# The mixer's loop with intermediate products in PSUM and the scan weights copied on the scalar engine

## The chip, the cores and the metric

The kernel runs on one core of a Trainium2 chip. The metric is the time of one execution on the device, in microseconds (us), as the median of several runs. The profile is of one execution of its own.

The engines are TensorE (PE, matrix products and transposes; PEld is its load of the stationary operand), VectorE (DVE), ScalarE (ACT), GpSimd (POOL), and SyncE (SP), whose queue issues the DMAs. They run in parallel and wait for each other by semaphores.

## The reference, cut to what matters

A block of three layers on 2 x 128 tokens of width 1024, all in fp32: cross attention, a state space mixer, and a mixture of experts. Only the mixer is changed:

```python
proj = layernorm(x) @ in_proj_w.T                    # gate 4096, x 4096, B 128, C 128, dt 64
gate, hBC, dt = split(proj)
hBC = silu(causal_conv(hBC, conv_w, 4 taps) + conv_b)
dt = softplus(dt + dt_bias); A = -exp(A_log)          # 64 heads of 64 channels
L = exp(segsum(A * dt))                               # 128 x 128 for each head, lower triangle
y = ((C @ B.T) * L) @ (x * dt) + D * x                # per head
yg = y * silu(gate)
out = norm_w * (yg * rsqrt(mean(yg * yg) + 1e-5)) @ out_proj_w.T
```

## The kernel before

The blocks run one after the other: attention, layernorm, `mixer_head_block` (B, C, dt and the vectors), `mixer_block`, layernorm, router, experts. `mixer_block` has 32 steps; step i makes 128 of the 4096 channels, that is two heads (j), for both batches (b). The two batches lie side by side: 256 columns (TOK).

Each fp32 product is made of three: an operand is split in a high part (a copy rounded to fp32r, `w_hi`) and a low part (the difference, `w_lo`), and hi x hi, lo x hi and hi x lo are added up. So each weight tile is loaded in rows, turned on VectorE (L1275, `m.wt`), copied to its high part on ScalarE (L1220) and subtracted for its low part on VectorE (x rows, L1280) or GpSimd (gate rows, L1187). The tiles of `out_proj` are columns, turned by TensorE in two halves through the bank SBK (L1372), high part on ScalarE (L1224), low part on VectorE (L1286).

A step in TensorE's order: turn x (L1388, into YBK), scan (L1393 and L1394: the strictly later triangle times the scan weights `atri_hi`, `atri_lo` into SBK, which gives the logarithms of L), project the gate (24 products into GBK), turn the first half of the columns, project the x of the next step (into XBK), turn the second half, the products with the heads (L1408, into YBK), and the sums of the step before into banks 0 to 3 (12 products of 512 columns, at L70 to L72 as the projections).

The other engines beside it: GpSimd makes the scan weights (L1182: the triangle `tri` times a column of A dt, once for the high and once for the low part), the product of the exponentials with C B (L1194, `m.mt`), and y times gate, its square and the sum of squares (L1201 to L1203). ScalarE makes the exponentials (L1239), the tanh of gate and x (L1241, L1235; silu is made from tanh), the copy of x out of XBK into a padded tile (L1230) and the high parts. VectorE makes the convolution of four taps for each batch by itself (L1114, then six times L1112), x (L1290), x times dt in two parts (L1303), the gate (L1314), y (L1319), its product with norm_w and gate (L1325, `m.ynw`), and the low part of that (L1330).

Each engine takes its instructions in the order written. Loops are hardware loops (`Fori`) over pairs of steps, with the first or last steps written out. The SP queue issues eight row loads and one column load for each step, behind one semaphore (`turned`). In every engine's order, the weights of later steps are made within the current step, with two slots for most tiles.

Of the kernel before, what the change touches and what calls it, by code (L numbers as in the profile page):

```python
# [21 lines left out]
P = 128  # L22
# [1097 lines left out]
def mixer_block(nc, sem, in_proj, out_proj, t, m):  # L1120

    SBK, YBK, XBK, GBK = t.bank[4], t.bank[5], t.bank[6], t.bank[7]
    rows_loaded = m.rows_loaded
    cols_loaded = [sem(f"mix_cols{s}") for s in range(2)]  # L1130
    turned, hi_rows, lo_x, lo_gate = (sem("mix_" + x) for x in ("turned", "hi", "lox", "logate"))
    cols_turned, hi_cols, lo_cols = (sem("mix_" + x) for x in ("colsturned", "hicols", "locols"))
    x_filled, x_copied, conved, tanh_x, xs_ready = (sem("mix_" + x) for x in ("x", "xcopied", "conved", "tanhx", "xs"))
    xt_filled, xdt_ready, atri_ready, s_filled, exp_done, m_ready = (
        sem("mix_" + x) for x in ("xt", "xdt", "atri", "s", "exp", "m"))
    gate_filled, tanh_g, y_filled, y_ready, ynw_ready, sq_done = (
        sem("mix_" + x) for x in ("gate", "tanhg", "y", "yready", "ynw", "sq"))
    yn_hi, yn_lo, mixed, sum_filled, var_ready, std_ready, rstd_ready = (
        sem("mix_" + x) for x in ("ynhi", "ynlo", "mixed", "sum", "var", "std", "rstd"))
    dchain, pchain = sem("mix_dchain"), sem("mix_pchain")  # L1140
    STEPS = XB
    W = 2
    CREDIT = 4

    with nc.Block() as block:
        @block.sync
        def _(sp):
            def load_rows(i, w, s):
                mixer_load_rows(sp, m, in_proj, i, w, s)

            def load_cols(i, s):
                src = out_proj.rearrange("(h p) i -> p h i", p=P)[:, :, bass.ds(i * P, P)]
                sp.dma_start(m.nat_c[:, s, :].rearrange("p (h i) -> p h i", h=KD), src).then_inc(cols_loaded[s], 16)

            def step(i, u):


                sp.wait_ge(turned, 2 * i + 7)
                load_rows(i + 2, 1, u)
                load_cols(i, u)  # L1160
                load_rows(i + 3, 0, 1 - u)

            sp.wait_ge(turned, CREDIT + 1)
            load_rows(2, 0, 0)
            with sp.Fori(0, STEPS // W - 2) as r:
                for u in range(W):
                    step(r * W + u, u)
            step(STEPS - 4, 0)
            for i in range(STEPS - 3, STEPS):
                sp.wait_ge(turned, min(2 * i + 7, 2 * STEPS + CREDIT))  # L1170
                if i + 2 < STEPS:
                    load_rows(i + 2, 1, i % W)
                load_cols(i, i % W)

        @block.gpsimd
        def _(pool):
            def scan_weights(i):

                tri = bc(bc(t.tri[:, :].rearrange("p (x y l) -> p x y l", x=1, y=1), 1, BATCH), 2, 2)
                for dst, src in ((m.atri_hi, m.a_hi[:, :, :].bitcast(F32)), (m.atri_lo, m.a_lo[:, :, :])):  # L1180
                    col = bc(src[:, :, bass.ds(i * 2, 2)].rearrange("p b (j l) -> p b j l", l=1), 3, SEQ)
                    ins = pool.tensor_tensor(dst[:, :].rearrange("p (b j l) -> p b j l", b=BATCH, j=2), tri, col, ALU.mult)  # L1182
                ins.then_inc(atri_ready, 1)

            def split_gate(i, s):
                pool.wait_ge(hi_rows, 2 * i + 2)
                pool.tensor_tensor(m.w_lo[:, s, 1, :], m.wt[:, 1, :], m.w_hi[:, s, 1, :].bitcast(F32),  # L1187
                                   ALU.subtract).then_inc(lo_gate, 1)

            def step(i, u, last=False):  # L1190
# [5 lines left out]
                if not last:  # L1196
                    scan_weights(i + 1)
                    split_gate(i + 1, 1 - u)
                pool.wait_ge(y_ready, i + 1)
                c = Chain(pool, pchain, 2 * i)  # L1200
# [4 lines left out]
            pool.sem_inc(sq_done, 1)  # L1205
            pool.sem_inc(lo_gate, 1)
            scan_weights(0)
            split_gate(0, 0)
            with pool.Fori(0, STEPS // W - 1) as r:
                for u in range(W):  # L1210
                    step(r * W + u, u)
            for i in range(STEPS - W, STEPS):
                step(i, i % W, i == STEPS - 1)

        @block.scalar
        def _(act):
            def hi(i, w, s):

                act.wait_ge(turned, 2 * i + (w + 1 + CREDIT))
                act.activation(m.w_hi[:, s, w, :], m.wt[:, w, :], ACT.Copy).then_inc(hi_rows, 1)  # L1220

            def hi_half_cols(i, s, half):
                act.wait_ge(cols_turned, 2 * i + (half + 1 + CREDIT))
                act.activation(m.w_hi[:, s, 2, half * HALF:(half + 1) * HALF], SBK[:, :], ACT.Copy).then_inc(hi_cols, 1)  # L1224

            def copy_x(i):

                act.wait_ge(x_filled, i + 1)
                act.wait_ge(conved, i + 1)
                act.activation(m.xpad[:, :, 3:3 + SEQ], XBK[:, 0:TOK].rearrange("p (b s) -> p b s", b=BATCH),  # L1230
                               ACT.Copy).then_inc(x_copied, 1)

            def tanh_of_x(i):
                act.wait_ge(conved, i + 2)
                act.activation(m.th[:, :], m.z[:, :], ACT.Tanh, scale=0.5).then_inc(tanh_x, 1)  # L1235

            def step(i, u, last=False, rows=True):
# [4 lines left out]
                if not last:  # L1242
                    hi(i + 1, 1, 1 - u)
                hi_half_cols(i, u, 0)
                if rows:
                    hi(i + 2, 0, u)
                if not last:
                    copy_x(i + 1)
                hi_half_cols(i, u, 1)
                if not last:  # L1250
                    tanh_of_x(i + 1)
                act.wait_ge(ynw_ready, i + 1)
                act.activation(m.yn_hi[:, u, :], m.ynw[:, :], ACT.Copy).then_inc(yn_hi, 1)

            hi(0, 0, 0)
            hi(0, 1, 0)
            copy_x(0)
            hi(1, 0, 1)
            tanh_of_x(0)
            with act.Fori(0, STEPS // W - 1) as r:  # L1260
                for u in range(W):
                    step(r * W + u, u)
            step(STEPS - 2, 0, rows=False)
            step(STEPS - 1, 1, last=True, rows=False)
# [4 lines left out]
        def _(dve):  # L1269
            def turn_rows(i, w, s, landed):  # L1270

                dve.wait_ge(lo_gate if w else lo_x, i + 1)
                dve.wait_ge(rows_loaded[w][s], landed)

                dve.transpose(m.wt[:, w, :].rearrange("p (k b o) -> p b k o", k=KD, b=4),  # L1275
                              m.nat[:, s, w, :].rearrange("p (b k h) -> p b k h", b=4, k=KD)).then_inc(turned, 1)

            def split_x_rows(i, s):
                dve.wait_ge(hi_rows, 2 * i + 1)
                dve.tensor_tensor(m.w_lo[:, s, 0, :], m.wt[:, 0, :], m.w_hi[:, s, 0, :].bitcast(F32),  # L1280
                                  ALU.subtract).then_inc(lo_x, 1)

            def split_half_cols(i, s, half):
                at = (slice(None), s, 2, slice(half * HALF, (half + 1) * HALF))
                dve.wait_ge(hi_cols, 2 * i + (half + 1))
                dve.tensor_tensor(m.w_lo[at], SBK[:, :], m.w_hi[at].bitcast(F32), ALU.subtract).then_inc(lo_cols, 1)  # L1286

            def make_x(i, s):
                dve.wait_ge(tanh_x, i + 1)
                dve.scalar_tensor_tensor(m.xs[:, s, :], m.th[:, :], 1.0, m.z[:, :], ALU.add,  # L1290
                                         ALU.mult).then_inc(xs_ready, 1)

            def convolve(i):
                dve.wait_ge(x_copied, i + 1)
                conv(dve, dchain, CONV_LINKS * i, t, m, i, conved)

# [770 lines left out]
```

## Time and profile before

| | |
|---|---|
| median of 3 runs | 2112.05 us (2109.77 to 2115.07) |
| the profiled execution | 2117.88 us, its span 2116.2 us |
| TensorE busy | 94% of the span |
| VectorE, ScalarE, GpSimd busy | 63%, 42%, 44% |
| mixer loop, first to last exponential | 837.0 to 1227.5 us |

The span is the time from the first to the last instruction. Busy shares are averages over stages with different limits; the mixer's loop is one stage of about a fifth of the span.

### The profile page before, as it was taken

To read this page: it belongs to the slowest core of one execution; us is meant where nothing else is said; L and a number is where in the kernel's file an instruction comes from. 1 tells how busy PE (TensorE), PEld (TensorE's weight loads), DVE (VectorE), ACT (ScalarE), POOL (GpSimd) and SP (SyncE) were. 2 spreads that over 40 slices of the span, in tenths; PEclk is the share of its full clock that TensorE was granted. 3 is DMA by queue.
4 is the path that set the end of the run, shared out by engine and by line. 5 is a ranking of instruction groups with operands and counts; after the bars stand their busy time and mean duration, and the time that the engine had idled before them with its cause. 6 is when DMAs were issued, how large, how long until landed. Compare 5 with 4: busy or idle time off the path is not lost. (4 is left out here: it accounts for less than half of the span.)

```text
span 2116.2 us, 36981 instructions
## 1 busy us (share of the span) xinstructions
PE 1981.9 (94%) x13432; PEld 1808.8 (85%) x13432; DVE 1327.5 (63%) x2395; ACT 880.8 (42%) x1335; POOL 920.8 (44%) x508
## 2 busy tenths in 40 slices
PE   7999999699999966999999969999999999999998
PEld 6989989588998955888787848999999999999998
DVE  6353353345435345899999956667677667667665
ACT  4343443335334333344433425444444444444443
POOL 0011211011121111666666625666666666666664
PEclk9999999799999977999999978999999999999999
DMA  7311101310111013444444349999999999999990
GB/s 214 96 33 38 51 31 41 100 41 25 36 50 31 31 55 103 120 119 119 123 128 131 95 74 208 211 206 194 186 189 189 198 175 198 196 185 187 190 192 21
DMA packets 335181, 254.23 MB, mean 120 GB/s; under 512 B 52244, under 2 KB 325718, under 8 KB 335032
## 3 DMA queue, kind: packets, MB, share of 16 engines
q1 hardware_dynamic: 335032, 252.25, 57.0%
q8 instruction: 93, 1.52, 0.3%
q14 instruction: 56, 0.46, 0.1%
HBM read 251.14 MB, written 1.05 MB: 119 GB/s over the span
## 5 line engine op out<-in xcount | busy, mean ns | idle before, releaser
L1695 POOL TENSOR_TENSOR f_w_lo<-f_wt,f_w_hi 128x1024 fp32r<-128x1024 f32 x198 | 540.3, 2729 | 310.3 <-ACT f_w_hi L1712 310.2
L70 PE MATMUL bank<-t_xn_hi,f_w_hi 128*128 128x256 f32 x1584 | 443.6, 280 | 2.2 <-DVE f_w_lo L1764 1.7
L72 PE MATMUL bank<-t_xn_hi,f_w_lo 128*128 128x256 f32 x1584 | 443.0, 280 | 0.0
L71 PE MATMUL bank<-t_xn_lo,f_w_hi 128*128 128x256 f32 x1584 | 443.0, 280 | 0.0
L1712 ACT ACTIVATE f_w_hi<-f_wt 128x1024 fp32r<-128x1024 f32 x297 | 314.1, 1058 | 78.1 <-DVE f_wt L1750 77.8
L70 PEld LDWEIGHTS bank<-t_xn_hi,f_w_hi 128*128 128x128 f32 x1584 | 299.3, 189 | 7.1 <-DVE f_w_lo L1764 2.4
L71 PEld LDWEIGHTS bank<-t_xn_lo,f_w_hi 128*128 128x128 f32 x1584 | 299.5, 189 | 3.7
L72 PEld LDWEIGHTS bank<-t_xn_hi,f_w_lo 128*128 128x128 f32 x1584 | 299.3, 189 | 0.0
L1750 DVE STREAM_TRANSPOSE f_wt<-f_nat 128x512 f32<-128x512 f32 x396 | 245.5, 677 | 9.1 <-PEq L1449 9.0
L1770 DVE TENSOR_TENSOR f_sgc<-bank,comb 128x256 f32<-128x256 f32 x99 | 42.0, 424 | 258.3 <-ACT bank L1719 253.4
L328 POOL TENSOR_TENSOR a_w_lo<-a_w_nat,a_w_hi 128x1024 fp32r<-128x1024 f32 x31 | 74.9, 2416 | 253.5 <-ACT a_w_hi L375 253.5
L1719 ACT ACTIVATE bank<-bank 128x256 f32<-128x256 f32 x99 | 36.4, 368 | 332.8 <-PE bank L72 332.8
L70 PE MATMUL bank<-t_xn_hi,m_w_hi 128*128 128x256 f32 (+1 forms) x536 | 155.7, 291 | 1.9 <-DVE m_w_lo L1280 1.9
L71 PE MATMUL bank<-f_w_lo,f_a_hi 128*128 128x512 f32 x396 | 155.4, 392 | 0.0
L70 PE MATMUL bank<-f_w_hi,f_a_hi 128*128 128x512 f32 x396 | 155.1, 392 | 0.0
L72 PE MATMUL bank<-f_w_hi,f_a_lo 128*128 128x512 f32 x396 | 154.2, 389 | 0.0
L71 PE MATMUL bank<-t_xn_lo,m_w_hi 128*128 128x256 f32 (+1 forms) x536 | 152.3, 284 | 0.0
L72 PE MATMUL bank<-t_xn_hi,m_w_lo 128*128 128x256 f32 (+1 forms) x536 | 152.2, 284 | 0.0
L70 PE MATMUL bank<-a_wv_hi,a_ctx_hi 128*128 128x256 f32 x512 | 145.2, 284 | 0.3 <-DVE a_v_lo L547 0.3
L72 PE MATMUL bank<-a_wv_hi,a_ctx_lo 128*128 128x256 f32 x512 | 145.1, 283 | 0.0
L71 PE MATMUL bank<-a_wv_lo,a_ctx_hi 128*128 128x256 f32 x512 | 145.0, 283 | 0.0
L316 POOL TENSOR_TENSOR a_wk_lo<-a_kv_nat,a_wk_hi 128x512 fp32r<-128x512 f32 x16 | 20.9, 1304 | 278.3 <-ACT a_wk_hi L359 278.1
(288 smaller groups left out, 4860.6 us busy)
## 6 DMA issues: line engine op xcount, KB each, us to landing
f_nat<-in_L_ffn_w SPq DMA_DIRECT2D x352, 256.0 KB, 6.9
m_nat<-in_L_attn_in_proj_w SPq DMA_DIRECT2D x256, 128.0 KB, 3.2
f_nat_c<-in_L_ffn_w SPq DMA_DIRECT2D x64, 512.0 KB, 11.5
a_w_nat<-in_L_xattn_Wo SPq DMA_DIRECT2D x32, 512.0 KB, 3.3
m_nat_c<-in_L_attn_out_proj_w SPq DMA_DIRECT2D x32, 512.0 KB, 5.0
f_nat_c<-in_L_ffn_w SPq DMA_DIRECT2D x32, 384.0 KB, 8.4
f_nat<-in_L_ffn_shared_w SPq DMA_DIRECT2D x44, 256.0 KB, 9.8
a_p<-in_L_xattn_Wq SPq DMA_DIRECT2D x16, 512.0 KB, 5.6
```

What stands on the lines that cost most here:

```text
L70: pe.matmul(out, sh, mh, start=first and i == 0, stop=False)
L71: pe.matmul(out, sh, ml, start=False, stop=False)
L72: mm = pe.matmul(out, sl, mh, start=False, stop=last and i == n - 1)
L316: pool.tensor_tensor(a.wk_lo[:, :, :], a.kv_nat[:, 0, :, :], a.wk_hi[:, :, :].bitcast(F32), ALU.subtract).then_inc(wk_lo, 1)
L328: pool.tensor_tensor(wo_split(u, False), a.w_nat[:, :], wo_split(u, True).bitcast(F32), ALU.subtract).then_inc(wo_lo, 1)
L1695: pool.tensor_tensor(f.w_lo[:, at.par, w, :], f.wt[:, at.par, w, :], f.w_hi[:, at.par, w, :].bitcast(F32), ALU.subtract).then_inc(lo_done, 1)
L1712: act.activation(f.w_hi[:, at.par, w, :], f.wt[:, at.par, w, :], ACT.Copy).then_inc(hi_done, 1)
L1719: act.activation(silu_of(at), GBK[at.par][:, 0:TOK], ACT.Silu).then_inc(silu_done, 1)
L1750: ins = dve.transpose(to[:, 2 * e:2 * e + 2], f.nat[:, at.slot, n:n + 2, :].rearrange("p c (k h) -> p c k h", k=KD))
L1770: dve.tensor_tensor(f.sgc[:, at.par, :], silu_of(at), share, ALU.mult).then_inc(weighted, 1)
```

## The change

The order of the step and the place of several products change:

- Scan weights: eight copies on ScalarE of the 128x128 triangle, each scaled by a column of A dt (4 for the high part, 4 for the low part), in place of two products on GpSimd.
- The convolution reads x from XBK. ScalarE makes the tap of the current token with the bias, VectorE the three others, each for both batches at once. The padded tile is not used here any longer.
- Three intermediate products lie in the second half of a PSUM bank: the tanh of x (TANH_X in XBK), y (YV in YBK), y times gate (YG in GBK).
- norm_w is applied in ScalarE's copy (high part) and in VectorE's subtraction (low part). The square is made on ScalarE; GpSimd only adds.
- TensorE projects the next x before the first half of the columns is turned, and the gate after it. The orders of ScalarE and VectorE are changed too.
- All loops of the block are written out. The semaphore `turned` becomes one for x and one for the gate, and the loads are asked for earlier.

The diff, cut to its core (lines taken away are those of the functions above; `high_x`, `high_gate`, `high_cols`, `turn_x`, `turn_gate`, `split_x`, `split_cols`, `weigh` and `mix_heads` issue the same instructions as before under new names):

```diff
+    TANH_X, YV, YG = XBK[:, TOK:2 * TOK], YBK[:, TOK:2 * TOK], GBK[:, TOK:2 * TOK]
...
         @block.sync
+            def load_x(i):
+                if i < STEPS:
+                    sp.wait_ge(turned_x, i - 1)
+                    mixer_load_rows(sp, m, in_proj, i, 0, i % 2)
+            def load_gate(i):
+                if i < STEPS:
+                    sp.wait_ge(turned_gate, i - 1)
+                    mixer_load_rows(sp, m, in_proj, i, 1, i % 2)
+            def load_cols(i):
+                if i < STEPS:
+                    if i >= 2:
+                        sp.wait_ge(cols_turned, 2 * i - 2)
...
+            load_cols(0)
+            load_x(2)
+            load_gate(2)
+            load_cols(1)
+            load_x(3)
+            for i in range(STEPS):
+                load_gate(i + 3)
+                load_x(i + 4)
+                load_cols(i + 2)
...
         @block.gpsimd
-                    ins = pool.tensor_tensor(dst[:, :].rearrange("p (b j l) -> p b j l", b=BATCH, j=2), tri, col, ALU.mult)
...
-                c.link(pool.tensor_tensor(m.yg[:, :], m.y[:, :], m.sg[:, :], ALU.mult))
-                c.link(pool.tensor_tensor(m.yg[:, :], m.yg[:, :], m.yg[:, :], ALU.mult))
-                pool.tensor_tensor(m.sumsq[:, :], m.sumsq[:, :], m.yg[:, :], ALU.add).then_inc(sq_done, 1)
...
+            def add_squares(i):
+                pool.wait_ge(squared, i + 1)
+                if i:
+                    pool.wait_ge(sq_added, i)
+                pool.tensor_tensor(m.sumsq[:, :], m.sumsq[:, :], m.sq[:, :], ALU.add).then_inc(sq_added, 1)
+            split_gate(0)
+            for i in range(STEPS):
+                weigh(i)
+                if i + 1 < STEPS:
+                    split_gate(i + 1)
+                add_squares(i)
...
         @block.scalar
+            def scan_weights(i):
+                if i:
+                    act.wait_ge(s_filled, i)
+                for dst, src in ((m.atri_hi, m.a_hi[:, :, :].bitcast(F32)), (m.atri_lo, m.a_lo[:, :, :])):
+                    for b in range(BATCH):
+                        for j in range(2):
+                            at = (2 * b + j) * SEQ
+                            ins = act.activation(dst[:, at:at + SEQ], t.tri[:, :], ACT.Copy,
+                                                 scale=src[:, b, 2 * i + j:2 * i + j + 1])
+                ins.then_inc(atri_ready, 1)
...
+            def first_tap(i):
                 act.wait_ge(x_filled, i + 1)
+                act.activation(m.z[:, :], XBK[:, 0:TOK], ACT.Identity, bias=m.convb[:, i:i + 1],
+                               scale=m.convw[:, i, 3:4]).then_inc(tapped, 1)
             def tanh_of_x(i):
+                act.wait_ge(conved, 3 * i + 3)
+                act.activation(TANH_X, m.z[:, :], ACT.Tanh, scale=0.5).then_inc(tanh_x, 1)
+            def step(i):
                 act.wait_ge(s_filled, i + 1)
                 act.activation(m.e[:, :], SBK[:, :], ACT.Exp).then_inc(exp_done, 1)
+                if i + 1 < STEPS:
+                    high_gate(i + 1)
+                if i + 2 < STEPS:
+                    high_x(i + 2)
+                if i + 1 < STEPS:
+                    first_tap(i + 1)
+                high_cols(i, 0)
+                if i + 1 < STEPS:
+                    tanh_of_x(i + 1)
+                    scan_weights(i + 1)
                 act.wait_ge(gate_filled, i + 1)
                 act.activation(m.thg[:, :], GBK[:, 0:TOK], ACT.Tanh, scale=0.5).then_inc(tanh_g, 1)
+                high_cols(i, 1)
+                act.wait_ge(yg_ready, i + 1)
+                if i:
+                    act.wait_ge(sq_added, i)
+                act.activation(m.sq[:, :], YG, ACT.Square).then_inc(squared, 1)
+                if i >= 2:
+                    act.wait_ge(mixed, i - 1)
+                act.activation(m.yn_hi[:, i % 2, :], YG, ACT.Copy, scale=m.normw[:, i:i + 1]).then_inc(yn_hi, 1)
+            scan_weights(0)
+            high_x(0)
+            high_gate(0)
+            first_tap(0)
+            high_x(1)
             tanh_of_x(0)
...
         @block.vector
+            def convolve(i):
+                dve.wait_ge(tapped, i + 1)
+                for late in range(1, 4):
+                    if late > 1:
+                        dve.wait_ge(conved, 3 * i + late - 1)
+                    z = by_batch(m.z[:, :])[:, :, late:]
+                    dve.scalar_tensor_tensor(z, by_batch(XBK[:, 0:TOK])[:, :, 0:SEQ - late], m.convw[:, i, 3 - late:4 - late], z,
+                                             ALU.mult, ALU.add).then_inc(conved, 1)
             def make_x(i):
                 dve.wait_ge(tanh_x, i + 1)
+                dve.scalar_tensor_tensor(m.xs[:, i % 2, :], TANH_X, 1.0, m.z[:, :], ALU.add, ALU.mult).then_inc(xs_ready, 1)
+            def step(i):
...
+                if i + 1 < STEPS:
+                    turn_gate(i + 1)
+                if i + 2 < STEPS:
+                    turn_x(i + 2)
+                if i + 1 < STEPS:
+                    convolve(i + 1)
+                split_cols(i, 0)
+                if i + 1 < STEPS:
+                    make_x(i + 1)
+                if i + 2 < STEPS:
+                    split_x(i + 2)
                 dve.wait_ge(tanh_g, i + 1)
+                dve.scalar_tensor_tensor(m.sg[:, :], m.thg[:, :], 1.0, GBK[:, 0:TOK], ALU.add, ALU.mult).then_inc(sg_ready, 1)
                 dve.wait_ge(y_filled, i + 1)
+                dve.scalar_tensor_tensor(YV, m.xs[:, i % 2, :], m.dcol[:, i:i + 1], YBK[:, 0:TOK], ALU.mult,
                                          ALU.add).then_inc(y_ready, 1)
                 dve.wait_ge(y_ready, i + 1)
+                dve.wait_ge(sg_ready, i + 1)
+                dve.tensor_tensor(YG, YV, m.sg[:, :], ALU.mult).then_inc(yg_ready, 1)
+                split_cols(i, 1)
                 dve.wait_ge(yn_hi, i + 1)
+                dve.scalar_tensor_tensor(m.yn_lo[:, i % 2, :], YG, m.normw[:, i:i + 1], m.yn_hi[:, i % 2, :].bitcast(F32),
+                                         ALU.mult, ALU.subtract).then_inc(yn_lo, 1)
...
         @block.tensor
+            def project_gate(i):
+                pe.wait_ge(lo_gate, i + 1)
+                if i:
+                    pe.wait_ge(yn_lo, i)
+                project(pe, t, m, GBK[:, 0:TOK], 1, i % 2).then_inc(gate_filled, 1)
...
+            project_x(0)
+            for i in range(STEPS):
+                turn_x(i)
+                scan(i)
+                if i + 1 < STEPS:
+                    project_x(i + 1)
+                turn_cols(i, 0)
+                project_gate(i)
+                turn_cols(i, 1)
+                mix_heads(i)
+                if i:
+                    sum_products(i - 1)
+            sum_products(STEPS - 1)
```

## Rows read from the trace of the kernel before

**Rows 1.** The exponentials' tile: duration ns min/median/max, first and last start us.
```profile
L1239 ACT ACTIVATE m_e<-bank x32: 578/584/602, 837.0 to 1227.5; 128x512 f32<-128x512 f32 x32
```

**Rows 2.** One steady step by windows: length, then busy us (xcount) PE, PEld, DVE, ACT, POOL, PEclk, DMA share, GB/s.
```profile
1002.92:1015.58 12.66, 11.57 (x84) 10.15 (x82) 11.73 (x21) 5.09 (x10) 7.99 (x8) 1.00 0.46 124
```

**Rows 3.** The waits of the mixer's loop, 850 to 1230 us: total, times, longest.
```profile
PEld bank L1388 <- DVE m_xs L1290: 22.3, 30, 0.9
```

**Rows 4.** TensorE in the timeline of one step: start us, us.
```profile
1006.61 0.66 PE L1372 MATMUL bank<-t_ident,m_nat_c 128*128 128x128 f32 x4 [0.64 <-DVE m_w_lo L1286]
...
1007.91 0.48 PE L70 MATMUL bank<-m_w_hi,m_yn_hi 128*128 128x512 f32 x1
...
1011.25 0.44 PE L1388 MATMUL bank<-t_ident,m_xs 128*128 128x128 f32 x2 [0.29 <-DVE m_xs L1290]
...
1011.85 0.50 PE L1393 MATMUL bank<-m_atri_hi,t_after 128*128 128x512 f32 x1 [0.16 <-DVE m_w_lo L1286]
...
1012.42 0.28 PE L70 MATMUL bank<-t_xn_hi,m_w_hi 128*128 128x256 f32 x1
...
1015.22 0.60 PE L1372 MATMUL bank<-t_ident,m_nat_c 128*128 128x128 f32 x4
...
1015.58 0.37 PE L70 MATMUL bank<-t_xn_hi,m_w_hi 128*128 128x256 f32 x1
```

**Rows 5.** VectorE, ScalarE and GpSimd in the timeline of the same step.
```profile
1011.72 1.03 DVE L1325 SCALAR_TENSOR_TENSOR m_ynw<-m_y,m_normw,m_sg 128x256 f32<-128x256 f32 x1
...
1012.79 0.42 ACT L1253 ACTIVATE m_yn_hi<-m_ynw 128x256 fp32r<-128x256 f32 x1 [2.63 <-DVE m_ynw L1325]
...
1013.79 1.29 POOL L1194 TENSOR_TENSOR m_mt<-m_e,m_gm 128x512 f32<-128x512 f32 x1 [1.31 <-ACT m_e L1239]
...
1013.82 1.55 DVE L1330 TENSOR_TENSOR m_yn_lo<-m_ynw,m_yn_hi 128x256 fp32r<-128x256 f32 x1
...
1015.29 0.47 DVE L1303 TENSOR_TENSOR m_xdt<-bank,m_dth 128x128 f32<-128x128 f32 x2
...
1015.68 2.35 DVE L1275 STREAM_TRANSPOSE m_wt<-m_nat 128x1024 f32<-128x1024 f32 x2
```

**Rows 6.** Line 1330, the low part: duration ns min/median/max.
```profile
L1330 DVE TENSOR_TENSOR m_yn_lo<-m_ynw,m_yn_hi x32: 410/1526/1546, 850.8 to 1235.3; 128x256 fp32r<-128x256 f32 x32
```

**Rows 7.** VectorE's groups by line and form, whole span: busy us, mean ns.
```profile
L1286 DVE TENSOR_TENSOR m_w_lo<-bank,m_w_hi 128x512 fp32r<-128x512 f32 x64 | 43.8, 684 | 8.2 <-ACT m_w_hi L1224 8.2
...
L1280 DVE TENSOR_TENSOR m_w_lo<-m_wt,m_w_hi 128x1024 fp32r<-128x1024 f32 x32 | 38.8, 1212 | 4.9 <-ACT m_w_hi L1220 4.9
...
L1319 DVE SCALAR_TENSOR_TENSOR m_y<-m_xs,m_dcol,bank 128x256 f32<-128x256 f32 x32 | 15.0, 468 | 1.6 <-PE bank L1408 1.6
...
L1314 DVE SCALAR_TENSOR_TENSOR m_sg<-m_thg,bank 128x256 f32<-128x256 f32 x32 | 12.1, 379 | 4.0 <-ACT m_thg L1241 4.0
...
L1775 DVE TENSOR_TENSOR bank<-bank,f_sgc 128x256 f32<-128x256 f32 x99 | 39.8, 402 | 4.0 <-PE bank L72 4.0
```

**Rows 8.** ScalarE's groups by line and form, whole span: busy us, mean ns.
```profile
L1220 ACT ACTIVATE m_w_hi<-m_wt 128x1024 fp32r<-128x1024 f32 x64 | 67.6, 1056 | 31.1 <-DVE m_wt L1275 31.0
...
L1224 ACT ACTIVATE m_w_hi<-bank 128x512 fp32r<-128x512 f32 x64 | 37.7, 589 | 8.8 <-PE bank L1372 8.4
...
L1241 ACT ACTIVATE m_thg<-bank 128x256 f32<-128x256 f32 x32 | 12.3, 384 | 58.2 <-PE bank L72 58.2
...
L987 ACT ACTIVATE m_e_dt<-m_nabs 128x128 f32<-128x128 f32 x1 | 0.3, 309 | 1.0 <-DVE m_nabs L1027 1.0
...
L1235 ACT ACT_TABLE_LOAD x1 | 1.3, 1283 | 0.0
...
L128 ACT ACTIVATE t_std<-t_meanvar,t_eps 128x1 f32<-128x1 f32 x4 | 1.2, 294 | 7.3 <-DVE t_meanvar L109 7.3
...
L438 ACT ACTIVATE a_psum<-t_eps 128x1 f32<-128x1 f32 x1 | 0.2, 203 | 0.0
```

**Rows 9.** The waits from 10 to 790 us, attention: idle time put down to issue.
```profile
PEld bank L784 <- issue: 4.0, 2, 3.8
```

More of the change, by code:

```diff
@@ L1147, in _ @@
         def _(sp):
[L1148 to L1161, printed above, removed]
@@ L1253, in step @@
[L1253 to L1258, printed above, removed]
-            tanh_of_x(0)
[L1260 to L1264, printed above, removed]
+                high_cols(i, 1)
+                act.wait_ge(yg_ready, i + 1)
@@ L1293, in convolve @@
-            def convolve(i):
-                dve.wait_ge(x_copied, i + 1)
-                conv(dve, dchain, CONV_LINKS * i, t, m, i, conved)
-            def step(r, u, last=False, rows=True):
-                i = r * W + u
+            def convolve(i):
[6 more added lines that the diff above has]
+                                             ALU.mult, ALU.add).then_inc(conved, 1)
@@ L1338, in _ @@
-            turn_rows(0, 1, 0, 64)
-            split_x_rows(0, 0)
-            turn_rows(1, 0, 1, 64)
-            split_x_rows(1, 1)
-            convolve(0)
-            make_x(0, 0)
-            with dve.Fori(0, STEPS // W - 1) as r:
-                for u in range(W):
-                    step(r, u)
-            step(STEPS // W - 1, 0, rows=False)
-            step(STEPS // W - 1, 1, last=True, rows=False)
+                dve.scalar_tensor_tensor(m.yn_lo[:, i % 2, :], YG, m.normw[:, i:i + 1], m.yn_hi[:, i % 2, :].bitcast(F32),
+                                         ALU.mult, ALU.subtract).then_inc(yn_lo, 1)
@@ L1350, in _ @@
+            turn_x(0)
+            turn_gate(0)
+            split_x(0)
+            turn_x(1)
+            split_x(1)
+            convolve(0)
+            make_x(0)
+            for i in range(STEPS):
+                step(i)
             dve.wait_ge(sum_filled, 1)
@@ L1374, in turn_half_cols, with turn_x @@
                 mm.then_inc(cols_turned, 1)
[L1376 to L1384 removed]
+            def turn_x(i):
                 pe.wait_ge(xs_ready, i + 1)
+                if i:
+                    pe.wait_ge(yg_ready, i)
@@ L1410, in step, with sum_products @@
                 mm.then_inc(y_filled, 1)
-                if not first:
-                    sum_products(i - 1, 1 - u)
-            pe.sem_inc(cols_turned, CREDIT)
+            def sum_products(i):
+                pe.wait_ge(lo_cols, 2 * i + 2)
+                pe.wait_ge(yn_lo, i + 1)
+                accumulate(pe, t, m, m.yn_hi[:, i % 2, :], m.yn_lo[:, i % 2, :], i % 2, i == STEPS - 1).then_inc(mixed, 1)
             zero_sums(pe, t)
-            project_x(0, 0)
-            step(0, 0, first=True)
-            step(0, 1)
-            with pe.Fori(1, STEPS // W - 1) as r:
-                for u in range(W):
-                    step(r, u)
-            step(STEPS // W - 1, 0)
-            step(STEPS // W - 1, 1, last=True)
-            sum_products(STEPS - 1, 1, last=True)
-            pe.wait_ge(sq_done, STEPS + 1)
+            project_x(0)
+            for i in range(STEPS):
+                turn_x(i)
[6 more added lines that the diff above has]
+                mix_heads(i)
+                if i:
+                    sum_products(i - 1)
+            sum_products(STEPS - 1)
+            pe.wait_ge(sq_added, STEPS)
             for b in range(BATCH):
```

209 lines of the change are left out of this document (70 added, 139 removed).

## The prediction

> **What bounds the kernel now.** I read the exponentials' row first, because one is made per step of the mixer: 32 starts from 837.0 to 1227.5 us, so the loop takes 390.5 us and one step 390.5/31 = 12.60 us [rows 1]. Then the busy time of one steady step: of 12.66 us TensorE is busy 11.57, VectorE 11.73, GpSimd 7.99, ScalarE only 5.09, DMA 0.46, at a granted clock of 1.00 [rows 2]. Two engines are nearly full, so the order of work has to say which one leads. The waits say that it is VectorE: wherever TensorE stood still in a step, what ended it was a VectorE instruction (the transposes of x alone lost 22.3 us on the weight load's side) [rows 3, 4].
>
> TensorE's timeline gives what a step costs it without waits [rows 4]: turning x 0.44 (0.60 less 0.16 of waiting), scan 0.57, one projection 2.80 (1012.42 to 1015.22), four turns of the output columns 0.36, the other four with the head products 1.30, the sums about 2.85 (from 1007.91 to 1011.25, less a wait of 0.29 to 0.73). With two projections: 0.44 + 0.57 + 5.60 + 0.36 + 1.30 + 2.85 = 11.1 us. So at most 1.5 us of a step, 31 x 1.5 = 47 us, can be had from this loop. Attention, router and experts are untouched.
>
> Why VectorE is full is seen in one pair. The low part of the normalised product ran 1013.82 to 1015.37 and GpSimd's product with the exponentials 1013.79 to 1015.08 [rows 5]. The same VectorE instruction takes 0.410 us at its shortest and 1.526 in the median [rows 6], although its shape never changes. Both its inputs are in SBUF. A subtraction of twice its length with one input in PSUM takes 0.684 in the mean [rows 7]. I read this as VectorE held up by GpSimd when it reads two SBUF tiles; L1325 at 1.04 [rows 5] is another.
>
> **The change, part by part.** VectorE per step before: busy 11.73. After, with durations of [rows 5, 7]: two products for the scan input 0.47 and two turned rows 2.35 as before; three taps over both batches, with a PSUM input and a pointer like L1319, 3 x 0.468, and two waits for the tap before (about 0.04 each, the gap from L1325's end at 1012.75 to ScalarE's start at 1012.79), 1.48 together; two column splits 1.37; x from PSUM like L1314 0.38; the x split 1.21; the gate 0.38; y 0.47; its product with the gate 0.40 (L1775 has that form, PSUM in and out); the low part 0.47. Sum 9.0. It is not the full engine any longer. GpSimd loses both scan weights and two of three squares operations; nothing on it is then in time with the x split (below), the one instruction left with two SBUF inputs.
>
> ScalarE gets the eight copies. A 128x128 activation from SBUF is 0.309; a pointer operand adds 0.294 - 0.203 = 0.091 [rows 8], so 0.40 each. Neighbouring activations overlap by about 0.09 (an estimate, after the 0.08 of VectorE in [rows 5]), so they follow at 0.31: 2.48 us for eight. From both sides: 0.22 apart if the pointer were free, 0.40 with no overlap. I take the middle, since the price of the pointer has its own row. The first tap is 0.38 + two pointers = 0.56 in place of the copy of x; a square of 0.38 and a pointer are new. ScalarE per step: about 8.7.
>
> So nobody is full, and the order decides. I lay one step on a clock that starts with the two products (L1303), each start at the later of the engine being free and the input being ready; successive instructions of an engine start some 0.08 before the one ahead has ended [rows 5].
> VectorE: products 0, gate rows 0.40 to 1.61, x rows to 2.75. ScalarE must wait for these: gate high part 1.65 to 2.71 (1.056 each, [rows 8]), x high part 2.79 to 3.85, and only then, though projection x had long been done (about 3.3), the first tap, 3.75 to 4.31. Taps on VectorE 4.35 to 5.82, column split 5.73 to 6.42. ScalarE: tanh of x 5.86 to 6.26, eight copies with starts from 6.17 on, gate tanh 8.65 to 9.03, second column copy to 9.53. The gate's tanh is thus queued behind the eight copies, and VectorE's gate, y and their product behind it: 9.07 to 9.45, to 9.84, 9.88 to 10.25. Then square 10.29 to 10.67, high part 10.58 to 11.05, low part 11.09 to 11.56, and the next step's products at 11.48. GpSimd's split of the gate weights runs 2.75 to 5.15 (a rough length), its sum of squares after 10.67; the x split, 6.63 to 7.84, is clear of both.
> TensorE in the same frame starts 0.48 earlier; it waits for the column split at 6.42, then 0.06 + 1.30 + 2.85 to 10.63 and 11.11 for the next products: 0.4 us of slack. The ring of VectorE and ScalarE sets the step: **11.5 us**.
>
> The reader may check the ring's make-up: from the products to the column split 6.42, the column split and its tanh to the end of the copies 2.3, gate tanh to y times gate 1.6, square and the two parts 1.3, of which the copies are the largest single item.
>
> 31 x (12.60 - 11.48) = 34.7 us less. Before the first and behind the last step I count nothing: the eight copies stand ahead of the first high part, but the convolution there has two batches merged.
>
> Every loop of the block is now written out. In the attention, which is written out too, TensorE has idle time that only instruction issue explains, one stretch near 3.8 us [rows 9]. I take one such stretch, rounded down, +3 us; bounds are nothing and, one per eight steps, 15. SP's queue still issues nine transfers a step in order, now each behind a semaphore of its own: gate rows of step i+3 and x rows of i+4 as soon as VectorE has turned the rows in their slot in step i, columns of i+2 after TensorE's second column turn of step i. Every transfer is asked for at least a step and a half before its use, earlier than the columns are now (for the step after next instead of the next); with a DMA share of 0.46 [rows 2] I cost this at nothing. Were the cover gone, the wait would stand at VectorE's turns, the head of the ring. Net: -31.7 us.
>
> The profiled execution took 2117.88 us (span 2116.2 and 1.7 around it), so it becomes 2086.2; the median of the runs, 2112.05, lies 5.8 lower and becomes **2080.3 us**.
>
> **The rivals.**
> A, the forecast, ring of VectorE and ScalarE at 11.3 to 11.7 us: 2074 to 2087. Chance 0.55.
> B, TensorE becomes the bound: if the copies follow at 0.22, they cost 1.76 and the ring closes at 10.8, below the 11.1 of TensorE. 31 x 1.5 = 47, less 0 to 3 for issue: 2065 to 2068, and to 2058 if turning x costs TensorE only 0.2. For it speaks how little is missing, 0.4 us a step; against it the pointer's row. 0.18.
> C, the copies do not overlap: 0.40 x 8 = 3.2, ring 12.2, 31 x 0.4 = 12: about 2103, 2096 if half overlap. 0.10.
> D, no change: PSUM operands do not free VectorE, because the 1.5 us of L1330 are waits of another kind. Then the low part (+1.1) and the x product (+0.6) stay long and the ring returns to 12.6 or above: 2106 to 2118. Against it: L1286, with one input in PSUM, has a mean of 0.684 for 512 columns, which leaves no room for held-up ones, although GpSimd works 7.99 of 12.66 us [rows 2, 7]. 0.06.
> E, slower: the engines run out of instructions. It decides from 35 us in total on, nine stretches of 3.8 us [rows 9]; with one such stretch in every two steps, 16 x 3.8 = 61 us, the time would be 2138. The attention has a few us in 780. 0.07.
> F, the square needs another function table. A table load takes 1.283 us [rows 8]; L1235 has one in its 32 executions, so exponential, tanh and copy share a table. With two per step, the first stands between the second column copy and the square (+0.5), the other before the exponential, where ScalarE waits anyway: ring 12.0, 2097. 0.04.
> The Trainium skill ("ScalarE: Activation LUTs", Table sets) lists relu, copy, identity and abs as in every set and does not name the square there; it puts a switch at 2.66 us with its drain. By that figure, an estimate, the two switches would lengthen a step by some 3 us instead and the kernel would be slower, near 2150. No row of this trace has a square, so nothing here tells which.
>
> **How the numbers follow.** A measurement of this kernel tells about 0.3% (6 us) from no change. A, B, C and the row-priced half of F are faster: 0.55 + 0.18 + 0.10 + 0.02 = 0.85. D is within: 0.06. Slower: E 0.07 and the other half of F 0.02. The range takes in A, B with its lower bound nearly whole, and most of C: 2060 to 2100, about 0.82 of the chance.
>
> **What the profile after would show.** Exponentials 11.5 us apart. The three VectorE products of x, y and gate under 0.5 us each, the low part 0.47 and never 1.5. VectorE busy 9.0, ScalarE 8.7, GpSimd about 4.4 of a step. Eight copies 0.40 long and 0.31 apart, with the gate's tanh right behind them and no wait for TensorE in front of it. TensorE waiting near 0.4 us, most before the second column turn. The forecast is wrong if the copies are shorter or stand outside the ring (B), if table loads show inside the loop (F), if issue waits recur (E), or if a PSUM operand on both sides costs VectorE clearly more than 0.40.

## The result

The changed kernel takes 2077.98 us in the median of 4 runs (2073.76 to 2081.66), the kernel before 2113.56 (2109.77 to 2115.53): a ratio of 0.983, 95% interval 0.981 to 0.986, so 1.7% faster. 2080.3 was forecast. The profiled execution took 2073.76 us, its span 2072.0.

The exponentials of the changed kernel, as [rows 1] (duration in ns, first and last start), and one step of it by windows, as [rows 2] (length, then busy time and count of PE, PEld, DVE, ACT, POOL; clock, DMA share, GB/s):

```profile
L1238 ACT ACTIVATE m_e<-bank x32: 597/598/601, 829.9 to 1184.6; 128x512 f32<-128x512 f32 x32
```
```profile
1013.24:1024.68 11.44, 11.21 (x81) 10.22 (x81) 8.49 (x17) 7.91 (x18) 4.43 (x4) 1.00 0.48 139
```

The 32 starts are 354.7 us apart, 11.44 us a step against 12.60; 11.48 was the forecast of the ring. VectorE has fallen from 11.73 to 8.49 of a step and ScalarE has risen from 5.09 to 7.91. No engine is full, and TensorE too waits.

ScalarE in one step (start, length; four copies per row):

```profile
1007.67 0.39 ACT L1234 ACTIVATE bank<-m_z 128x256 f32<-128x256 f32 x1 [1.09 <-DVE m_z L1303]
...
1008.00 1.26 ACT L1223 ACTIVATE m_atri_hi<-t_tri,m_a_hi 128x128 fp32r<-128x128 f32 x4
...
1009.17 1.26 ACT L1223 ACTIVATE m_atri_lo<-t_tri,m_a_lo 128x128 fp32r<-128x128 f32 x4
...
1010.34 0.36 ACT L1250 ACTIVATE m_thg<-bank 128x256 f32<-128x256 f32 x1
```

From the first copy's start at 1008.00 to the gate's tanh at 1010.34 it is 2.34 us, 0.29 a copy. The tanh has no wait in brackets: it waited for nothing but its place in ScalarE's queue. (A number in brackets behind a row is the idle time before it, with what ended it.) VectorE in the same step, with what it waited for:

```profile
1008.49 1.22 DVE L1289 TENSOR_TENSOR m_w_lo<-m_wt,m_w_hi 128x1024 fp32r<-128x1024 f32 x1
...
1010.73 0.42 DVE L1329 SCALAR_TENSOR_TENSOR m_sg<-m_thg,bank 128x256 f32<-128x256 f32 x1 [1.03 <-ACT m_thg L1250]
...
1011.59 0.43 DVE L1335 TENSOR_TENSOR bank<-bank,m_sg 128x256 f32<-128x256 f32 x1
...
1012.84 0.48 DVE L1338 SCALAR_TENSOR_TENSOR m_yn_lo<-bank,m_normw,m_yn_hi 128x256 fp32r<-128x256 f32 x1 [0.23 <-ACT m_yn_hi L1258]
...
1013.24 0.48 DVE L1314 TENSOR_TENSOR m_xdt<-bank,m_dth 128x128 f32<-128x128 f32 x2
```

The gate's product waits 1.03 us for that tanh; y's product with the gate takes 0.43 and the low part 0.48 instead of 1.53 in the median of [rows 6]; the next step's products start at 1013.24. TensorE, as [rows 4]:

```profile
1008.29 0.66 PE L1384 MATMUL bank<-t_ident,m_nat_c 128*128 128x128 f32 x4 [0.24 <-DVE m_w_lo L1295]
...
1012.49 0.38 PE L1393 MATMUL bank<-t_ident,m_xs 128*128 128x128 f32 x2
...
1012.75 0.47 PE L1400 MATMUL bank<-m_atri_hi,t_after 128*128 128x512 f32 x1
```

It waits once, for the column split, before 1008.29. Turning x takes 0.26 (1012.49 to the scan's start at 1012.75), not the 0.44 that the prediction read from [rows 4], where a wait stood beside it. The waits from 850 to 1190 us (total, times, longest), as [rows 3]:

```profile
DVE m_sg L1329 <- ACT m_thg L1250: 34.0, 31, 2.2
...
PEld bank L1384 <- DVE m_w_lo L1295: 12.1, 28, 0.4
...
PEld bank L1384 <- issue: 1.2, 1, 1.2
```

### The profile page after: what moved, and what is told of

It is laid out like the page before. It is cut to its first block and busy times, and to the rows that moved or that the text cites. A ratio compares the mean times of both kernels' runs of the same rounds, so it can differ in the third digit from the quotient of the medians.

```text
span 2072.0 us, 35490 instructions
## 1 busy us (share of the span) xinstructions
PE 1959.8 (95%) x13432; PEld 1799.9 (87%) x13432; DVE 1232.4 (59%) x2235; ACT 971.2 (47%) x1623; POOL 806.4 (39%) x380
```

## The experiments

Step times are the distance from first to last exponential, divided by 31, of each run's own profile; they leave out what the other stages did in that execution. The first steps of the loop still run at a lower granted clock (0.91 and 0.86 in the first two of the run with both orders changed, 1.00 in the third), by an amount that differs from run to run. So the table has, beside this mean, the median of the 31 single distances, which is free of that. Where the two differ in what they say, the median decides. A time without a ratio is that of one run. The comments in the diffs are this document's.

| run | time, us | mean step | median step |
|---|---|---|---|
| the kernel before | 2113.56 | 12.60 | 12.65 |
| the changed kernel | 2077.98 | 11.44 | 11.44 |
| copies taken out of the ring | 2065.56 | 11.13 | 11.13 |
| gate's tanh ahead of the copies | 2069.10 | 11.15 | 11.13 |
| eight more copies | 2162.36 | 13.91 | 13.78 |
| both orders of ScalarE changed | 2062.05 | 10.96 | 10.87 |
| the tap's order, weights on GpSimd | 2060.49 | 10.88 | 10.87 |
| the three tiles in SBUF | 2088.46 | 11.68 | 11.67 |
| both placements taken back | 2068.44 | 11.14 | 11.12 |
| old order, two tiles in PSUM | 2075.72 | 11.37 | 11.28 |
| old order, weights on ScalarE | 2117.55 | 12.73 | 12.65 |
| old order, loops written out | 2120.21 | 12.68 | 12.65 |
| both orders changed, tiles in SBUF | 2069.50 | 10.96 | 10.87 |

**The copies in the ring, taken out of it.** The scan weights by two GpSimd products again, issued after the product with the exponentials; all else as changed:

```diff
                     tanh_of_x(i + 1)
-                    scan_weights(i + 1)          # ScalarE, eight copies
...
                 weigh(i)
                 if i + 1 < STEPS:
+                    scan_weights(i + 1)          # GpSimd, two products
                     split_gate(i + 1)
```

> The changed kernel with the scan weights made by two products on GpSimd again; the rest as changed. Theory (the ring of VectorE and ScalarE sets the step of 11.44 us, and the eight copies, 2.34 us from the first to the gate's tanh, are in it): the ring loses 2.3 us and is no longer last; what is left is the way from the two turned row tiles over first tap, taps, column split, head products and sums back to x, 11.1 us. Loop 31 x 11.1 = 344 us instead of 354.7, time about 2068. Rival (TensorE or the taps' way already set the step): step stays 11.4, time 2078. Rival (GpSimd's products hold up the x split and with it the gate): 11.4 to 11.8.

Measured: 2065.56 us, ratio to the kernel before 0.978 (0.976 to 0.981). Exponentials, and a wait from 860 to 1150 us:

```profile
L1236 ACT ACTIVATE m_e<-bank x32: 597/598/602, 831.5 to 1176.6; 128x512 f32<-128x512 f32 x32
...
DVE m_xdt L1310 <- PE bank L1389: 18.5, 26, 0.7
```

(1176.6 - 831.5)/31 = 11.13 us a step. VectorE's products at the head of a step now wait for TensorE's turned x (0.7 us each), so the ring of VectorE and ScalarE is no longer last. The second named half of the change costs 0.31 us a step as it is placed.

**The same copies, one place later in the queue.**

```diff
                     tanh_of_x(i + 1)
-                    scan_weights(i + 1)
                 act.wait_ge(gate_filled, i + 1)
                 act.activation(m.thg[:, :], GBK[:, 0:TOK], ACT.Tanh, scale=0.5).then_inc(tanh_g, 1)
+                if i + 1 < STEPS:
+                    scan_weights(i + 1)
                 high_cols(i, 1)
```

> The changed kernel with the gate's tanh issued ahead of the eight copies instead of behind them; no work removed. Theory (the copies cost by their place in ScalarE's queue): the gate's tanh starts about 2.3 us earlier against the step's start, y and its products follow the head products instead, the step falls to 11.1 us, time about 2068. Rival (ScalarE's amount of work, or TensorE, sets the step): stays 11.4, time 2078.

Measured: 2069.10 us, ratio 0.980 (0.977 to 0.983).

```profile
L1238 ACT ACTIVATE m_e<-bank x32: 597/598/602, 834.2 to 1179.8; 128x512 f32<-128x512 f32 x32
```

(1179.8 - 834.2)/31 = 11.15 us. Nothing was taken away, yet the step falls as far as with the copies gone: their place cost, not their amount.

**Eight more copies** of the same form into a spare tile, ahead of the eight:

```diff
+                for n in range(8):
+                    act.activation(m.spare[:, n * SEQ:(n + 1) * SEQ], t.tri[:, :], ACT.Copy,
+                                   scale=m.a_lo[:, n % 2, 2 * i:2 * i + 1])
                 for dst, src in ((m.atri_hi, m.a_hi[:, :, :].bitcast(F32)), (m.atri_lo, m.a_lo[:, :, :])):
```

> The changed kernel with eight more copies of the same form in front of the eight, into a spare tile. Theory (the copies are in the ring): step 11.44 + 8 x 0.292 = 13.8 us, loop 427 us. Rival (they lie beside the bound): step rises by less than 1.9 us.

Measured: 2162.36 us.

```profile
L1241 ACT ACTIVATE m_e<-bank x32: 597/598/601, 839.4 to 1270.7; 128x512 f32<-128x512 f32 x32
```

(1270.7 - 839.4)/31 = 13.91 us, 2.47 more. This mean holds a few steps of 14.3 to 15.0 us in stretches with a granted clock of 0.93 or less; the median step is 13.78, 2.34 more than 11.44, which is what eight copies take (8 x 0.292). So no slack stood beside them, as a ring that sets the step must show. A bound by TensorE would have hidden a part.

**Both orders of ScalarE changed**, the tanh as above and the first tap ahead of the x rows' high part:

```diff
-                if i + 2 < STEPS:
-                    high_x(i + 2)
                 if i + 1 < STEPS:
                     first_tap(i + 1)
+                if i + 2 < STEPS:
+                    high_x(i + 2)
```

> The gate's tanh ahead of the copies, and the first tap ahead of the high part of the x rows. Theory: the way over the taps falls by the 0.4 us that the first tap waited for ScalarE beyond the projection of x, below TensorE's own 11.0 us; step 11.0 us, TensorE without waits in it, time about 2064. Rival: the high part that is now later delays the x split and the gate behind it, 11.1 to 11.4.

Measured: 2062.05 us, ratio 0.976 (0.973 to 0.979). Exponentials, and a wait from 860 to 1150 us:

```profile
L1238 ACT ACTIVATE m_e<-bank x32: 597/598/600, 831.3 to 1171.0; 128x512 f32<-128x512 f32 x32
...
ACT m_z L1229 <- PE bank L72: 13.9, 26, 0.5
```

(1171.0 - 831.3)/31 = 10.96 us, with two first steps of 11.96 and 12.41 us at the lower clock and 10.87 in the median. The first tap now waits 0.5 us for the projection in each step, which it did in only two steps of the changed kernel, and no row of TensorE waiting for anyone is left among the waits.

**The tap's order with the weights on GpSimd**, the first edit of this section and the swap of the last one together:

```diff
-                    scan_weights(i + 1)          # ScalarE
...
+                    scan_weights(i + 1)          # GpSimd
...
-                    high_x(i + 2)
                 if i + 1 < STEPS:
                     first_tap(i + 1)
+                if i + 2 < STEPS:
+                    high_x(i + 2)
```

> The changed kernel with the scan weights on GpSimd and the first tap ahead of the high part of the x rows. Theory: TensorE's own work sets the step as in the run with both orders changed, 10.96 us, time about 2062. Rival: GpSimd's split of the gate weights, 2.1 us later than with the copies on ScalarE, holds up the x split and the step: 11.1 us or more.

Measured: 2060.49 us, ratio 0.975 (0.973 to 0.977), the fastest version of the study though within the error of the one above. The engines in a window of 50 us:

```profile
950.00:1000.00 50.00, 50.00 (x364) 46.55 (x364) 41.16 (x70) 25.52 (x44) 28.50 (x23) 1.00 0.50 141
```

TensorE is busy 50.00 of 50 us. What the rival named did happen, the x split is held up by GpSimd:

```profile
1003.00 1.67 DVE L1285 TENSOR_TENSOR m_w_lo<-m_wt,m_w_hi 128x1024 fp32r<-128x1024 f32 x1
```

1.67 us in place of 1.22, but it lies beside TensorE's work, and the step is 10.88 us, (1171.2 - 833.9)/31. The 0.08 us to the run above are the clock of its first steps: the median is 10.87 in both, which is TensorE's own time for a step.

**The three tiles back in SBUF**, the rest as changed:

```diff
-    TANH_X, YV, YG = XBK[:, TOK:2 * TOK], YBK[:, TOK:2 * TOK], GBK[:, TOK:2 * TOK]
+    TANH_X, YV, YG = m.th[:, :], m.y[:, :], m.yg[:, :]
```

> The changed kernel with tanh of x, y and y times gate in SBUF instead of PSUM; scan weights stay on ScalarE. Theory (a VectorE instruction with two SBUF inputs is held up only while GpSimd works): of the four only the low part meets GpSimd (its sum of squares), by some 0.4 us; step 11.8 us. Rival (PSUM operands are what freed VectorE): two of them or more go back to 1.0 to 1.5 us and the step to 12.6.

Measured: 2088.46 us, 11.68 us a step. VectorE's and GpSimd's rows of one step:

```profile
1010.20 0.43 DVE L1335 TENSOR_TENSOR m_yg<-m_y,m_sg 128x256 f32<-128x256 f32 x1
...
1011.15 0.73 POOL L1189 TENSOR_TENSOR m_sumsq<-m_sumsq,m_sq 128x256 f32<-128x256 f32 x1 [5.53 <-ACT m_sq L1255]
...
1011.51 0.65 DVE L1338 SCALAR_TENSOR_TENSOR m_yn_lo<-m_yg,m_normw,m_yn_hi 128x256 fp32r<-128x256 f32 x1 [0.28 <-ACT m_yn_hi L1258]
```

Two SBUF inputs alone cost nothing: y times gate takes 0.43 as from PSUM. Only the low part, begun while GpSimd added squares, is longer, and ends 0.28 after GpSimd's end at 1011.88. PSUM is worth 0.24 us a step here, 7 us of the 36, as it shortens the ring. The low part makes 0.17 of it (0.65 against 0.48); the rest is mostly ScalarE's: its tanh of x, square and high part take 0.417, 0.418 and 0.493 us in the median of this run and 0.388, 0.385 and 0.468 with the tiles in PSUM.

**Both placements taken back:** the tiles in SBUF and the weights on GpSimd. What is left of the change is the order, but also the convolution (first tap on ScalarE, the others for both batches at once), norm_w in the two parts, and the square on ScalarE.

```diff
-    TANH_X, YV, YG = XBK[:, TOK:2 * TOK], YBK[:, TOK:2 * TOK], GBK[:, TOK:2 * TOK]
+    TANH_X, YV, YG = m.th[:, :], m.y[:, :], m.yg[:, :]
...
-                    scan_weights(i + 1)          # ScalarE
...
+                    scan_weights(i + 1)          # GpSimd
```

> The changed order with neither placement: scan weights on GpSimd and the three tiles in SBUF. Theory (overlap with GpSimd decides): the x product meets GpSimd's split of the gate weights (+0.6 us) and the low part its sum of squares, but the ring has lost the copies; step 11.1 to 11.4 us. Rival (the two placements are the gain): step 12.4 or more.

Measured: 2068.44 us, 11.14 us a step, better than the change itself.

```profile
1007.13 0.71 DVE L1304 SCALAR_TENSOR_TENSOR m_xs<-m_th,m_z 128x256 f32<-128x256 f32 x1
```

The x product meets GpSimd's split of the gate weights and takes 0.71 instead of 0.41, without effect: with the weights on GpSimd the tiles' place is worth nothing (11.13 with PSUM). So the rest of the change is enough by itself. Which part of the rest is not shown, since no run has the new order with the old convolution. But the order is not all of it. The taps on VectorE, over the whole span, in the kernel before and then in the changed one (the first of three such rows):

```profile
L1112 DVE SCALAR_TENSOR_TENSOR m_z<-m_xpad,m_convw,m_z 128x128 f32<-128x128 f32 x204 | 56.2, 339 | 0.0
...
L1114 DVE TENSOR_SCALAR m_z<-m_xpad,m_convw,m_convb 128x128 f32<-128x128 f32 x68 | 30.2, 483 | 23.1 <-ACT m_xpad L1230 22.9
```
```profile
L1303 DVE SCALAR_TENSOR_TENSOR m_z<-bank,m_convw,m_z 128x254 f32<-128x254 f32 x32 | 15.4, 481 | 50.6 <-ACT m_z L1229 50.6
```

Six instructions of 0.34 us and two of 0.48 became three of 0.48. From the start of the first to the end of the last it was 2.50 us (1007.21 to 1009.71) and is 1.51, so VectorE has 1.0 us less to do in each step, wherever the instructions stand.

**PSUM in the old order.** Two tiles only, in the second half of XBK, with a wait of TensorE for the low part before it projects x, and one of VectorE for its x product before it makes the weighted product:

```diff
-                act.activation(m.th[:, :], m.z[:, :], ACT.Tanh, scale=0.5).then_inc(tanh_x, 1)
+                act.activation(XBK[:, TOK:2 * TOK], m.z[:, :], ACT.Tanh, scale=0.5).then_inc(tanh_x, 1)
...
-                dve.scalar_tensor_tensor(m.ynw[:, :], m.y[:, :], ...
+                dve.scalar_tensor_tensor(XBK[:, TOK:2 * TOK], m.y[:, :], ...
```

> The kernel before with tanh of x and the weighted product (L1325) written to the second half of XBK; TensorE waits for the low part before it projects x. Theory: x product 1.00 to 0.42 us, low part 1.53 to 0.43 us, VectorE 1.7 us less per step; the step falls to 11.3 to 11.9 us. Rival (these are not waits for GpSimd, or VectorE is not the bound): the durations or the step stay.

Measured: 2075.72 us, 11.37 us a step. So PSUM is worth 1.23 us a step in the old order (1.37 by the medians), and these two tiles alone bring the old kernel as far as the whole change did (2077.98, 11.44). The gains do not add up: PSUM alone gives 1.2, the change without either placement 1.5, and all together 1.2, because the next bound, TensorE with the way over the taps, lies at 11.1 and the copies stand in the ring. VectorE, then GpSimd:

```profile
1002.05 0.42 DVE L1290 SCALAR_TENSOR_TENSOR m_xs<-bank,m_z 128x256 f32<-128x256 f32 x1
...
1003.70 1.75 DVE L1280 TENSOR_TENSOR m_w_lo<-m_wt,m_w_hi 128x1024 fp32r<-128x1024 f32 x1
...
1005.38 0.41 DVE L1332 TENSOR_TENSOR m_yn_lo<-bank,m_yn_hi 128x256 fp32r<-128x256 f32 x1
```
```profile
1003.58 0.79 POOL L1203 TENSOR_TENSOR m_sumsq<-m_sumsq,m_yg 128x256 f32<-128x256 f32 x1
...
1004.77 1.84 POOL L1194 TENSOR_TENSOR m_mt<-m_e,m_gm 128x512 f32<-128x512 f32 x1 [0.40 <-ACT m_e L1239]
```

The x product is 0.42 and the low part 0.41. The held-up instruction is now the x split, 1.75 us, and the holding goes both ways: GpSimd's product with the exponentials, begun under the split, takes 1.84 instead of 1.29.

The kernel before holds the same test in itself. In four steps of its loop the low part slips through: there VectorE takes 0.41 us and GpSimd, begun at nearly the same moment, 1.59. One of the four, the exponentials at its two ends first:

```profile
888.03 0.60 ACT L1239 ACTIVATE m_e<-bank 128x512 f32<-128x512 f32 x1
...
899.98 0.58 ACT L1239 ACTIVATE m_e<-bank 128x512 f32<-128x512 f32 x1
```
```profile
888.71 1.59 POOL L1194 TENSOR_TENSOR m_mt<-m_e,m_gm 128x512 f32<-128x512 f32 x1 [1.32 <-ACT m_e L1239]
888.73 0.41 DVE L1330 TENSOR_TENSOR m_yn_lo<-m_ynw,m_yn_hi 128x256 fp32r<-128x256 f32 x1
```

This step lasts 11.95 us, as the three others like it do (from 863.45, 988.52 and 1164.98); all others from the third on, with a low part of 1.52 to 1.55, last 12.65. So this one held-up instruction costs 0.70 us a step in the kernel before, with nothing in the program changed. Why these four slip through is open.

**The weights on ScalarE in the old order**, loops written out, the copies laid into ScalarE's idle time:

```diff
                 act.activation(m.thg[:, :], GBK[:, 0:TOK], ACT.Tanh, scale=0.5).then_inc(tanh_g, 1)
+                    scan_weights(i + 1, 0)       # four copies, high part
...
                 hi_half_cols(i, u, 1)
+                    scan_weights(i + 1, 1)       # four copies, low part
                     tanh_of_x(i + 1)
```

> The kernel before, loops written out (12.68 us a step by itself), with the scan weights as eight copies on ScalarE and no product on GpSimd: four copies in ScalarE's idle time behind the gate's tanh, four in that behind the second column copy. Theory: the products on GpSimd lay beside the turned rows, which they do not hold up, so nothing is gained: 12.6 to 12.8 us. Rival (relieving GpSimd frees VectorE): 12.2 us or less.

Measured: 2117.55 us, 12.73 us a step, 12.65 in the median as in the kernel before: nothing gained. VectorE, then GpSimd:

```profile
1013.60 1.53 DVE L1341 TENSOR_TENSOR m_yn_lo<-m_ynw,m_yn_hi 128x256 fp32r<-128x256 f32 x1
```
```profile
1013.55 1.29 POOL L1191 TENSOR_TENSOR m_mt<-m_e,m_gm 128x512 f32<-128x512 f32 x1 [1.30 <-ACT m_e L1246]
```

The low part still meets the product with the exponentials and takes 1.53; the weights never stood in its way.

**Loops written out, nothing else**, on each engine as here on TensorE:

```diff
-            with pe.Fori(1, STEPS // W - 1) as r:
+            for r in range(1, STEPS // W - 1):
```

> The kernel before with the mixer's hardware loops written out and nothing else. Theory (loops cost nothing here): step 12.6 us as before. Rival (branches and registers cost part of the step): 12.0 to 12.4 us.

Measured: 2120.21 us, 12.68 us a step, against 12.60. This is no price of the written-out loops: the median step is 12.65 in both, and the 0.08 us of the means are the four short steps of the kernel before, of which this run has none. In the waits from 860 to 1150 us stands, here and then in the kernel before:

```profile
PEld bank L1393 <- issue: 10.6, 23, 0.5
```
```profile
PEld bank L1393 <- DVE m_w_lo L1286: 9.2, 23, 0.4
```

TensorE's weight load stops before the scan in each step of both kernels, for 0.46 and 0.40 us; the profile gives the idle time another name.

**Order and tap changed, tiles in SBUF.**

```diff
-    TANH_X, YV, YG = XBK[:, TOK:2 * TOK], YBK[:, TOK:2 * TOK], GBK[:, TOK:2 * TOK]
+    TANH_X, YV, YG = m.th[:, :], m.y[:, :], m.yg[:, :]
...
-                    high_x(i + 2)
...
+                    high_x(i + 2)
...
-                    scan_weights(i + 1)          # ahead of the gate's tanh
...
+                    scan_weights(i + 1)          # behind it
```

> Gate's tanh ahead of the copies, first tap ahead of the x rows' high part, and the three tiles in SBUF. Theory: the low part is held up by 0.2 us, which lies beside TensorE's work; step 10.96 to 11.0 us. Rival (with the order right, PSUM still frees part of the step): 11.2 us or more.

Measured: 2069.50 us, 10.96 us a step. Its step equals the one with PSUM, 10.96 in the mean and 10.87 in the median; the 7.4 us between their whole times lie outside the loop (the first exponential starts 8.6 us later), where the programs are the same.

## Why the prediction was right, point by point

- **What bounds the kernel.** VectorE with held-up instructions was right: moving two operands alone gave 1.23 us a step, and within the kernel before the steps whose low part is not held up are 0.70 us shorter.
- **VectorE's and ScalarE's amounts.** 9.0 forecast, 8.5 measured; 8.7 against 7.9. Both sums added whole durations though neighbouring ones overlap (of ScalarE's only the copies were spaced). The ring, laid out with overlaps, was not affected.
- **The ring.** 11.48 against 11.44. The pointer's price (0.40 a copy; 0.39 measured) and the overlap (0.31 apart; 0.29) were good to 0.02, which over eight copies makes 0.14 us; the three taps took 1.51 against 1.48, y's product with the gate 0.43 against 0.40. Ring membership of the copies is shown three ways: taken out, moved, doubled.
- **TensorE's own 11.1 us.** Slightly too high: with no waits it takes 10.87, mostly since turning x was read at 0.44 and is 0.26.
- **Issue, +3 us.** Too high in the loop, where one wait of 1.2 us shows.
- **Loads, at nothing.** No wait for a transfer shows among the waits of the loop.
- **The total.** Loop 35.8 us less, forecast 34.7. In the profiled execution the span is 44.2 less; of the rest, 7.2 us lie ahead of the mixer's block, whose last input for it (L1051) started at 819.9 us before and now at

```profile
L1051 DVE SCALAR_TENSOR_TENSOR m_gm<-bank,t_tri x1: 418/418/418, 812.7 to 812.7; 128x256 f32<-128x256 f32 x1
```

  in code that is the same, at a mean granted clock of 0.977 over the whole execution against 0.969. The median moved by 35.6, as the loop did. That the total came within 2.3 us is in part luck: the ring's 0.04 us a step and the 3 us for issue that did not come made it 4 us too high, and the median before, taken again at 2113.56 instead of 2112.05, gave 1.5 back.
- **The rivals.** B (TensorE the bound) was near, and comes true with two groups of ScalarE instructions moved, at 2062, inside the 2058 to 2068 that B named. D (PSUM frees nothing) fell in the old order. In the changed kernel PSUM is worth little (0.24 us a step, nothing with the weights on GpSimd), for a reason the prediction did not weigh: the rest of the change already leaves only short overlaps with GpSimd (x product 0.71, low part 0.65 us). E: one issue wait. F: the loop has no table load, and the square, 0.385 us, is ordinary; so neither of the two prices that the prediction set on a switch could be tried. Its second was also worked out wrongly: some 3 us a step more than 11.48 is 31 x 1.9 = 58 us above the kernel before, near 2173 with the 3 us for issue, not 2150.
- **What was read too kindly.** The prediction costed the change as one, and so could not see that the two PSUM tiles or the rest would each have been enough. It saw that the copies are the ring's largest item, but did not say that in place of GpSimd's products they are a loss. The move to ScalarE costs 0.31 us a step, 10 us in all.

## What to carry to other kernels

When nobody is full, lay one step out on one clock, engine by engine, in queue order; find the ring; then ask of each item on it whether something else needs its result next. Here moving the gate's tanh and the first tap ahead of others on ScalarE gave 0.5 us a step, more than either placement gave in the new order. Work moved off an engine is a gain only if it held someone up there: GpSimd was busy 7.99 us of 12.66, and its weights stood in nobody's way. Test the parts of a change apart: here the two tiles in PSUM alone did as well as the whole change, and the change without its placements did better. And look for odd steps before explaining a mean: four short ones showed what a held-up instruction costs, and would else have passed for a price of written-out loops.

## What the runs showed of the hardware

- A VectorE instruction with two SBUF inputs is held up when begun under one of GpSimd: the 256-column ones take 0.42 us beside an idle GpSimd and 0.65 to 1.55 when begun under one. It then ends at GpSimd's end plus its own length, less some 0.13 us: 0.28 us behind it for 256 columns, 1.08 for 1024 (own length 1.21; the x split at 1003.70 in the old order with PSUM, behind GpSimd's end at 1004.37). With one input in PSUM the same instructions took 0.41 to 0.48 whatever GpSimd did. A PSUM output with both inputs in SBUF does not free it: the weighted product of that run still took 0.79.
- It goes the other way too: GpSimd's 1.29 us product took 1.84 when begun under such a VectorE instruction, and 1.59 where both began within 0.02 us and VectorE kept its 0.41. The Trainium skill ("SBUF — State Buffer", Who interferes with whom) says that a VectorE instruction with two SBUF inputs contends with a GpSimd instruction that reads SBUF, and that the order of issue decides who is blocked. The 1.53 and the 1.84 us agree; in the four short steps GpSimd's recorded start is the earlier one by 0.01 to 0.02 us, too close to tell the order.
- Small ScalarE copies of 128 columns with a scale pointer cost 0.39 us, and 0.29 in a row.
- Writing the hardware loops out changed nothing in the old order: 12.65 us a step in the median with either.
